# VectorE copies half of the shifted probabilities, and one unit is stored from a buffer of its own

### Which function is being tuned?

```python
B, C, H, W, P, G = 16, 256, 96, 96, 16, 8
pos  = resize(pos_embed, (1, c, h, w), 'bilinear')              # 64x64 to 96x96
q    = einsum('bchw,dc->bhwd', x + pos, q_w) + q_b              # per pixel
k, v = prototypes[0] @ k_w.T + k_b, prototypes[0] @ v_w.T + v_b # 16 prototypes
attn = softmax(einsum('bnc,pc->bnp', q, k) * c ** -0.5)         # 16 probabilities a pixel
out  = einsum('bnp,pc->bnc', attn, v)                           # as an image
out  = einsum('bchw,dc->bdhw', out, out_w) + out_b
dw   = conv3x3(out, dw_w, depthwise, padding='SAME')
out  = out + gelu(batchnorm(dw))
y    = out + x
return groupnorm(y, 8 groups, over c/8, h and w) * gn_g + gn_b  # float32, 16x256x96x96
```

### Which lines change?

VectorE now writes the second half of the rows of `Tlow` (`shift_second`, three copies a block), and ScalarE's three DMAs a block write the first half, one tile earlier. Unit 1 of an image is normalised into `staged`, a buffer of its own, so its place is loaded as soon as it is normalised. The other stores are issued one unit ahead of the reload of the unit before. GpSimd waits at unit 6 for the probabilities of the next image's last block. In the middle block of an image the first logits and their turn come later, and so does the VectorE addition behind them. The loops of SyncE and GpSimd are unrolled.

```diff
@@ -53,10 +53,13 @@
 T2_SECOND = (3, 3, 3)
 T2_THIRD = (3, 3, 4)
 T2_FOURTH = (4, 4, 5)
-FIRST_LOGITS = (0, 0, 0)
+FIRST_LOGITS = (0, 1, 0)
+STAGED = 1
+LAG = 1
+PAUSE = 6
 SECOND_LOGITS = (4, 4, 5)
-TURN = ((1, 5), (1, 5), (1, 6))
-SHIFT_AFTER = (3, 3, 4)
+TURN = ((1, 5), (3, 5), (1, 6))
+SHIFT_AFTER = (2, 2, 3)
 WT_SCALE = 256.0
 PLAIN_TOP = 16.0
 PACKED = 3
@@ -109,6 +112,7 @@
         bnw = sb("bnw", [P, 3, HALVES])
         mag = sb("mag", [P, 4, HALVES])
         l0c = sb("l0c", [P, 1])
+        staged = sb("staged", [P, HROWS * W])
 
 
         SL = HALVES * PIX
@@ -152,6 +156,7 @@
         exp_done, soft_step, probs_ready = sem("exp_done"), sem("soft_step"), sem("probs_ready")
         t2_done, t2_copied = sem("t2_done"), sem("t2_copied")
         low_in = [sem(f"low_in{k}") for k in range(2)]
+        shift_step, low_ready = sem("shift_step"), sem("low_ready")
         sq_done = sem("sq_done")
         tot_done, group_done, group_copied = sem("tot_done"), sem("group_done"), sem("group_copied")
         norm_done = sem("norm_done")
@@ -174,6 +179,10 @@
 
             r0, n, h = SPANS[u]
             return image(j)[:, h, r0:r0 + n, :].rearrange("p y x -> p (y x)")
+
+        def normalised(j, u):
+
+            return staged[:, :] if u == STAGED else place(j, u)
 
         def tile_of(k, n):
 
@@ -252,24 +261,39 @@
 
 
 
-            def store_and_reload(i, j, reload):
-
-                for q in range(STEPS):
-                    for u in (2 * q, 2 * q + 1):
-                        until(sp, norm_done, UNITS * (2 * i + j) + u + 1)
-                        sp.dma_start(unit(out, 2 * i + j, u), place(j, u)).then_inc(stored[j * UNITS + u], 16)
-                    for u in (2 * q, 2 * q + 1):
-                        if reload:
-                            until(sp, stored[j * UNITS + u], 16 * (i + 1))
-                            load(2 * i + j + 2, j, u)
-
-            store_and_reload(0, 0, True)
-            with sp.Fori(1, PAIRS - 1) as i:
-                store_and_reload(i - 1, 1, True)
-                store_and_reload(i, 0, True)
-            store_and_reload(PAIRS - 2, 1, True)
-            store_and_reload(PAIRS - 1, 0, False)
-            store_and_reload(PAIRS - 1, 1, False)
+            def store(i, j, u):
+                until(sp, norm_done, UNITS * (2 * i + j) + u + 1)
+                sp.dma_start(unit(out, 2 * i + j, u), normalised(j, u)).then_inc(stored[j * UNITS + u], 16)
+
+            def reload(i, j, u):
+                if u == STAGED:
+                    until(sp, norm_done, UNITS * (2 * i + j) + u + 1)
+                else:
+                    until(sp, stored[j * UNITS + u], 16 * (i + 1))
+                load(2 * i + j + 2, j, u)
+
+            def store_and_reload(i, j):
+
+                store(i, j, 0)
+                reload(i, j, STAGED)
+                reload(i, j, 0)
+                store(i, j, STAGED)
+                for u in range(2, UNITS):
+                    store(i, j, u)
+                    if u >= 2 + LAG:
+                        reload(i, j, u - LAG)
+                for u in range(UNITS - LAG, UNITS):
+                    reload(i, j, u)
+
+            def store_all(i, j):
+                for u in range(UNITS):
+                    store(i, j, u)
+
+            for i in range(PAIRS - 1):
+                for j in range(2):
+                    store_and_reload(i, j)
+            for j in range(2):
+                store_all(PAIRS - 1, j)
             for u in range(2 * UNITS):
                 sp.wait_ge(stored[u], 16 * PAIRS)
 
@@ -313,15 +337,14 @@
                 step(nc.gpsimd.tensor_tensor(aff[:, 4, :], par[:, GN_B, :], aff[:, 3, :], ALU.subtract))
                 for u in range(UNITS):
                     h = SPANS[u][2]
-                    at_u = place(j, u)
-                    nc.gpsimd.tensor_scalar(at_u, at_u, aff[:, 2, h:h + 1], aff[:, 4, h:h + 1],
+                    if u == PAUSE and b < B - 1:
+                        pool.wait_ge(probs_ready, BLOCKS * (b + 2))
+                    if u == STAGED:
+                        until(pool, stored[(1 - j) * UNITS + STAGED], 16 * ((b + 1) // 2))
+                    nc.gpsimd.tensor_scalar(normalised(j, u), place(j, u), aff[:, 2, h:h + 1], aff[:, 4, h:h + 1],
                                             ALU.mult, ALU.add).then_inc(norm_done, 1)
 
-            normalise(0, 0)
-            with pool.Fori(1, PAIRS - 1) as i:
-                normalise(2 * i - 1, 1)
-                normalise(2 * i, 0)
-            for b in (B - 3, B - 2, B - 1):
+            for b in range(B):
                 normalise(b, b % 2)
 
 
@@ -474,6 +497,7 @@
                 k1, n1 = (k, n - 1) if n else ((k - 1) % RING, COUNT[(k - 1) % BLOCKS] - 1)
                 if n == 0:
                     until(pe, low_in[k % 2], 48 * (RING // 2 * i + k // 2 + 1))
+                    until(pe, low_ready, RING * i + k + 1)
                 low_taps(k, n, 0)
                 if before:
                     until(pe, gelu_done, at)
@@ -568,12 +592,11 @@
                 act.wait_ge(sub_done, 2 * m + 2)
                 nc.scalar.activation(E[:, :, :], E[:, :, :], ACT.Exp).then_inc(exp_done, 1)
 
-            def shift_probs(t, kb, buf):
-
-
-                act.wait_ge(t2_copied, T2G * (t + 1))
+            def shift_first(t, kb, buf):
+
+                act.wait_ge(t2_copied, T2G * t + 2)
                 flat = T[2 * NP:3 * NP, buf, :, :].rearrange("p y x -> p (y x)")
-                n = (WINDOWS[kb] - 1) * TW
+                n = sum(GROUPS[kb][:2]) * TW - 2
                 for dx in range(3):
                     act.dma_start(Tlow[dx * NP:(dx + 1) * NP, buf, 0:n], flat[:, dx:n + dx]).then_inc(low_in[buf], 16)
 
@@ -616,7 +639,7 @@
 
             exponent(0)
             take_pos(2)
-            shift_probs(0, 0, 0)
+            shift_first(0, 0, 0)
 
             def body(i):
                 for k in range(RING):
@@ -630,7 +653,7 @@
                         gelu(k, n).then_inc(gelu_done, 1)
                         squares(i, k, SQUARES[kb][n])
                         if n == SHIFT_AFTER[kb] and fronted(t + 1):
-                            shift_probs(t + 1, (k + 1) % BLOCKS, (k + 1) % 2)
+                            shift_first(t + 1, (k + 1) % BLOCKS, (k + 1) % 2)
 
             passes(act, body)
             for n in (-2, -1):
@@ -817,6 +840,23 @@
                 nc.vector.tensor_copy(T[:, k % 2, first:first + rows, 2:2 + W],
                                       tr16[:, 0:rows * W].rearrange("p (y x) -> p y x", x=W)).then_inc(t2_copied, 1)
 
+            def shift_second(t, k):
+
+                kb, buf = k % BLOCKS, k % 2
+                first, end = sum(GROUPS[kb][:2]), WINDOWS[kb] - 1
+                dve.wait_ge(t2_copied, T2G * (t + 1))
+
+                def shifted(dx, top, src, row):
+                    n = (end - first) * TW - 2
+                    to, at = dx // 2 * 2 * NP, (first + row) * TW + dx
+                    window = T[src:src + top, buf, :, :].rearrange("p y x -> p (y x)")[:, at:at + n]
+                    return nc.vector.tensor_copy(Tlow[to:to + top, buf, first * TW:first * TW + n], window)
+
+                shifted(1, 2 * NP, 0, 1).then_inc(shift_step, 1)
+                shifted(2, NP, 2 * NP, 0)
+                dve.wait_ge(shift_step, t + 1)
+                shifted(0, NP, 2 * NP, 0).then_inc(low_ready, 1)
+
             def add_x(k, n, at):
 
                 dve.wait_ge(out_done, at + 1)
@@ -871,6 +911,7 @@
 
             for g in range(T2G):
                 copy_probs(0, 0, g, 0)
+            shift_second(0, 0)
 
             def body(i):
                 for k in range(RING):
@@ -893,6 +934,11 @@
                         if fronted(t + 1):
                             copy_probs(t + 1, (k + 1) % RING, g, PASS * i + BEFORE[k])
 
+                    def shift_ahead():
+
+                        if fronted(t + 1):
+                            shift_second(t + 1, (k + 1) % RING)
+
                     def finish_tile(n):
 
                         k1 = k if n >= 0 else (k - 1) % RING
@@ -900,7 +946,8 @@
                             add_x(k1, n if n >= 0 else COUNT[k1 % BLOCKS] + n, PASS * i + BEFORE[k] + n)
 
                     finish_tile(-2)
-                    front(add_l0, m, mb, 0)
+                    if kb != 1:
+                        front(add_l0, m, mb, 0)
                     ahead(sum_exp, t + 1)
                     ahead(invert_sum, t + 1)
                     finish_tile(-1)
@@ -910,6 +957,8 @@
                     ahead(high_again, t + 1, (k + 1) % BLOCKS)
                     if kb == 0 and begun:
                         sum_image(b, 1 - k // BLOCKS)
+                    if kb == 1:
+                        front(add_l0, m, mb, 0)
                     finish_tile(0)
                     if kb == 0 and begun:
                         take_means(b)
@@ -927,6 +976,7 @@
                     copy_ahead(3)
                     front(add_l0, m, mb, 1)
```

(1 more changed line is left out.)

### Where does the old version spend its time?

The page is one execution under the profiler, slowest core; times in us unless marked ns, Lnnn a source line. Parts: engine busy times, 40 slices in busy tenths (PEclk is TensorE's granted clock), DMA queues, the critical chain, the costliest instruction groups (busy, mean ns, idle before and its releaser), DMA issues.

```text
span 1235.2 us, 19586 instructions
## 1 busy us (share of the span) xinstructions
PE 983.6 (80%) x7200; PEld 378.7 (31%) x7200; DVE 743.3 (60%) x1515; ACT 809.6 (66%) x1152; POOL 348.8 (28%) x323
## 2 busy tenths in 40 slices
PE   5689798787968878797797878879787988878770
PEld 5433233222323322232232223323232322323220
DVE  2567667565756656575575657657565765656650
ACT  0058767586866767586585858668576866767770
POOL 2000512406051240604205060330506042060706
PEclk9889999898999989899898989989898998889995
DMA  9480487987878699687878879787897878789737
GB/s 341 159 309 12 147 291 255 284 291 248 293 266 284 250 301 295 227 299 234 299 250 297 291 241 293 242 303 263 293 304 240 292 248 300 251 292 303 266 110 306
DMA packets 62199, 323.36 MB, mean 262 GB/s; under 512 B 9120, under 2 KB 10400, under 8 KB 61856
## 3 DMA queue, kind: packets, MB, share of 16 engines
q1 hardware_dynamic: 57504, 307.42, 71.8%
q10 hardware_dynamic: 4608, 14.75, 5.8%
HBM read 156.40 MB, written 150.99 MB: 249 GB/s over the span
## 4 chain that ended last, share of the span: by engine, by line
issue 72%; POOL 24%; POOLq 3%
POOL ring L317 24%; POOLq L305 3%; POOL Tlow L284 0%; POOLq L73 0%; POOL ring L281 0%; POOL bnw L295 0%; POOLq L321 0%; POOL ring L279 0%; POOL bnw L292 0%; POOL bnw L297 0%; POOL T L288 0%; POOL ring L282 0%; POOL Z L285 0%; POOL T L289 0%; POOL A L280 0%
## 5 line engine op out<-in xcount | busy, mean ns | idle before, releaser
L615 ACT ACTIVATE acc_ps<-acc_ps,gb,gs 128x1024 f32<-128x1024 f32 (+1 forms) x288 | 335.4, 1165 | 329.3 <-PE acc_ps L460 211.9
L452 PE MATMUL acc_ps<-T,Wt 128*128 128x512 f16 (+1 forms) x1728 | 478.2, 406 | 1.2 <-DVE T L817 0.7
L834 DVE SCALAR_TENSOR_TENSOR ring<-acc_ps,ring 128x1024 f32<-128x1024 f32 (+1 forms) x288 | 347.1, 1205 | 61.4 <-PE acc_ps L467 59.5
L317 POOL TENSOR_SCALAR ring<-ring,aff 128x1536 f32<-128x1536 f32 x192 | 309.2, 1630 | 3.6 <-issue 3.6
L593 ACT ACTIVATE junk<-ring 128x1024 bf16<-128x1024 f32 (+1 forms) x288 | 298.5, 1037 | 0.9 <-DVE ring L834 0.9
L408 PE MATMUL lg_ps<-ring,A 128*32 128x384 f32 x1536 | 175.7, 583 | 114.6 <-DMA ring<-in_x 109.8
L307 POOL TENSOR_TENSOR aff<-gst 128x2 f32<-128x2 f32 x16 | 3.1, 195 | 861.1 <-DVE gst L848 861.1
L452 PEld LDWEIGHTS acc_ps<-T,Wt 128*128 128x128 f16 x1728 | 143.9, 98 | 291.3 <-issue 149.2
L460 PE MATMUL acc_ps<-Tlow,Wt 64*128 64x512 f16 x576 | 194.2, 406 | 28.1 <-DMA Tlow<-T 28.1
L467 PE MATMUL acc_ps<-T,Wt 64*128 64x512 f16 x576 | 183.1, 398 | 24.2 <-ACT acc_ps L615 23.6
L756 DVE TENSOR_TENSOR Ls<-lg_ps,L 128x384 f32<-128x384 f32 x96 | 53.6, 558 | 236.4 <-PE lg_ps L408 236.3
(11 more groups left out here) (106 smaller groups left out, 477.8 us busy)
## 6 DMA issues: line engine op xcount, KB each, us to landing
ring<-in_x SPq DMA_DIRECT2D x192, 768.0 KB, 6.2
out<-ring SPq DMA_DIRECT2D x192, 768.0 KB, 8.8
Tlow<-T ACTq DMA_DIRECT2D x48, 103.1 KB, 7.0
Tlow<-T ACTq DMA_DIRECT2D x48, 100.0 KB, 6.6
Tlow<-T ACTq DMA_DIRECT2D x48, 96.9 KB, 6.5
ring<-in_pos SPq DMA_DIRECT2D x1, 4096.0 KB, 15.4
ring<-in_kwT SPq DMA_DIRECT2D x1, 256.0 KB, 2.8
ring<-in_vwT SPq DMA_DIRECT2D x1, 256.0 KB, 3.0
```

Source lines behind the costliest of these rows:

```text
L317: nc.gpsimd.tensor_scalar(at_u, at_u, aff[:, 2, h:h + 1], aff[:, 4, h:h + 1], ALU.mult, ALU.add).then_inc(norm_done, 1)
L452: nc.tensor.matmul(acc, Wt[:, h * PASSES + dx, :], T[:, k % 2, 1 + y0:1 + y0 + rows, 1 + x0 + dx:1 + x0 + dx + cols], start=dx == 0 and no ...
L615: return nc.scalar.activation(flat, flat, ACT.Gelu, bias=gb[:, h:h + 1], scale=gs[:, h:h + 1])
L834: nc.vector.scalar_tensor_tensor(out=v, in0=acc.rearrange("p a (y x) -> p (a y) x", x=COLS)[:, 0:TILE_ROWS[k % BLOCKS], :], scalar=1.0, in ...
```

### What were the times without the change?

| | before |
|---|---|
| time, median of 3 (us) | 1229.62 (1226.11 to 1239.71) |
| profiled execution: own time, span (us) | 1237.07, 1235.2 |
| TensorE matmul busy (us, share) | 983.6 (80%) |
| VectorE busy | 743.3 (60%) |
| ScalarE busy | 809.6 (66%) |
| GpSimd busy | 348.8 (28%) |
| mean granted TensorE clock | 0.922 |
| HBM read, written (MB) | 156.40, 150.99 |

### What happened to the run time?

The edit saved 4.3% of the run time.

The changed kernel takes 1178.88 us (median of 4, 1178.29 to 1179.60) where before takes 1230.89 us (median of 4). The ratio is 0.957, with a 95% interval of 0.9515 to 0.9625. The profiled execution took 1178.29 us, its span is 1176.3 us and the mean granted clock of TensorE 0.946 (before: 1235.2 us and 0.922). The other three executions of after have a mean granted clock of 0.931 to 0.940 and nearly the same time, so how the gain splits between TensorE's busy and idle time is that of one execution.

What follows compares the result with a forecast made beforehand. The prediction took TensorE, busy 80% of the span and waiting mostly for data, as the bound: 1230 us less 83 us of waits plus 25 us for copies gives about 1172, set to 1168 us for the clock; range 1115 to 1222 us.

Steps and rivals of the forecast that it cites:

- the forecast side: Whole kernel: faster by over 1%, given a chance of 0.80, against 0.09 for within 1% and 0.11 for slower.
- all three of its terms: On TensorE's path: waits for x lose 65 us, waits for Tlow lose 18 us, VectorE's copies cost 25 us.
- Waits for x: TensorE before the logits: 109.8 us of waits lose about 60%, 65 us, as stores no longer hold up loads.
- Waits for the shifted rows: TensorE before the Tlow matmuls: waits lose some 18 of 28 us, with DMAs a tile earlier and half the bytes.
- The 144 copies: VectorE's copies into Tlow: 144 us of work, mostly beside TensorE's, with 25 us of it on the path.
- 1 us a copy: VectorE's copies into Tlow: estimated time for 1,600 elements, about 3 us a block and 144 us in all.
- 4 us on the clock: TensorE's granted clock, 0.922, rises a little with fewer gaps; this moved the forecast from 1172 to 1168 us.
- VectorE's addition: A copy delays the next tile's addition, whose buffer TensorE needs; 25 us of copy time put on the path.
- The floor: SyncE's DMA queue: 887 us of transfer, so an end below 1080 us is out of reach.
- Earlier issue of the DMAs: ScalarE's DMAs into Tlow start a tile earlier; with half the bytes, this takes some 18 us off TensorE's waits.

### Why was the prediction right, and where its terms were off?

The change has two parts. In the shifted rows' part VectorE writes half of the rows of `Tlow`. In the stores' part stores run a unit ahead, unit 1 has its own buffer, GpSimd pauses at unit 6, and the middle block's first logits come later.

**The main cause.** The change took away the late things that TensorE met in the second part of each image's period, and left the first part nearly as it was. From the start of an image's normalisation, TensorE comes after about 39 us to the logits that need the sixth unit of the new x, and it waits there or arrives just in time, in every kernel that was run (38.7 to 39.9 us on average). The table splits the period of an image at the start of these logits, in us, as means over 13 images of each trace:

| kernel | up to these logits | from there to the next image | of that busy | of that idle |
|---|---|---|---|---|
| before | 39.2 | 33.3 | 28.6 | 4.7 |
| the shifted rows' part alone | 38.7 | 31.9 | 28.7 | 3.2 |
| the stores' part alone | 39.9 | 30.4 | 28.6 | 1.7 |
| the whole change | 38.8 | 29.8 | 28.2 | 1.6 |
| the whole change without GpSimd's pause | 38.8 | 28.7 | 27.1 | 1.6 |

Of the 3.9 us an image that the whole change won, 3.5 us lie in the second part. There before waited 1.9 us for x (the late one at +64 us), 1.5 us for the shifted rows and 0.4 us for ScalarE; after waits for none of the three. With the shifted rows' part alone 2.4 us for x were left there, with the stores' part alone 0.7 us for the shifted rows. What was won in the first part was waited off again at +39 us.

**What the parts are worth.** Moving half of the shifted rows to VectorE brought the time to 0.974 of before by itself, and the stores' part to 0.982; the two multiply to the 0.957 of the whole change. The waits do not show this. The shifted rows' part alone brought the wait for them from 28.1 to 1.7 us, but the wait for x rose from 109.8 to 139.2 us. The stores' part alone brought x down to 69.9 us and the shifted rows up to 59.1 us. Each part made TensorE come sooner to what was still late in the first part of the image, and a wait there costs nothing more.

**The time.** The prediction said 1168 us with a range of 1115 to 1222 us; 1178.9 us was measured, in the range and on the forecast side. The sum was 83 us off TensorE's path against 25 us of cost. Its net of 58 us was near the measured 52 us, but all three of its terms were too high, two on the side of the gain and one on the side of the cost, and what TensorE gained at ScalarE and in its own busy time was left out or put low. That the net came out so near is in part luck.

**Waits for x, said to lose 65 us.** They lost 33.3 us (109.8 to 76.5 us). The argument, that a place turns over too slowly because its load waits for its pair's stores, held for the first load after an image and for the last ones: the wait of about 5.6 us some 18 us into each image is all but gone, and the last load of an image is issued at +59.3 instead of +67.1 us. It failed in between. The loads of the fifth and sixth unit need six stores and the loads before them on the same queue in either order: the sixth is issued at +31.7 instead of +32.4 us and takes 7.1 against 7.0 us to land. That is +38.8 against +39.4 us, and there TensorE now waits, some 4 us an image instead of 0.6 us. Putting unit 1 back in its own place, with the stores still a unit ahead, changed nothing (0.957), for the same reason: 1.7 us at the first logits were lost again 20 us later.

**Waits for the shifted rows, said to lose 18 of 28 us.** They lost 12.0 us in the whole change, and 26.4 us with the shifted rows' part alone. What is left in after, 16.1 us in 15 waits, is for VectorE in the first block after an image, 12 to 14 us into it, where its three copies run beside GpSimd's normalising. It lies in the first part of the image, so by the table it costs next to nothing: with unit 1 in its own place this wait was 8.7 us and the time the same.

**The 144 copies, said to cost 25 us of the path.** This was the step that was wrong. With the copies added to the kernel before and their output unused, the time was 0.998 of before (0.994 to 1.002), with 96 us more VectorE busy time. The prediction's 1 us a copy was also high: they take 0.76 us on average in after, and 0.54 to 0.56 us where GpSimd rests. VectorE had waited 236.3 us for the logits and 70.0 us for turned probabilities in before, so it had idle time for them; that the copies fell into just these waits is read from the sums, not followed copy by copy.

**What the sum left out.** TensorE's wait for ScalarE fell from 23.6 to 5.8 us. Its busy time fell from 983.6 to 961.6 us in the profiled execution, as its clock rose from 0.922 to 0.946; the prediction put 4 us on the clock. How much of these 22 us is the change's is uncertain: the other three executions of after had a clock of 0.931 to 0.940 at nearly the same time, and with unit 1 in its own place TensorE was busy 973.5 us at the same ratio. On the other side stand the new 17.8 us for VectorE's addition, which the prediction had named as a risk; they too lie in the first part of the image.

**The floor.** The prediction called an end below 1080 us out of reach for the DMA. Its own row gives 887 us of transfer, and nothing in it leads from 887 to 1080 us; no run tested the floor.

**Earlier issue of the DMAs.** The prediction gave two reasons for shorter waits, DMAs a tile earlier and half of their bytes. With the DMAs of the half rows issued as late as before, the kernel took 0.972 of before, the same as with the early issue (0.974). So the gain comes from the second half of the rows no longer going by DMA. Whether it is the smaller load on the DMA engines or the rows' earlier arrival was not told apart.

**GpSimd's pause**, on whose price the prediction was silent, costs time. Without it the whole change took 0.946 (0.940 to 0.951) instead of 0.957 (0.9515 to 0.9625) of before, each measured beside its own executions of before; with the shifted rows' part put back it took 1200.4 us without and 1213.6 us with the pause on one chip, a difference close to the noise. The pause protects four VectorE operations (2.2 instead of 6.7 us an image), but what they speed up ends in a longer wait for the same x at +39 us (3.8 us on average instead of 1.8 us). The logits behind it then take 2.46 instead of 1.65 us, because they run at half the clock more often, and that stands in the part of the image where nothing waits it off: 0.8 us of the 1 us an image that the pause costs. This is read from the two traces; no run changed the clock alone.

Open remains what in the stores' part gains. Unit 1's own buffer does not (0.957 with and without it); the order of the stores, the later logits in the middle block and the unrolled loops of SyncE and GpSimd were never taken apart. Open is also why the stores' part alone comes 0.7 us later to the logits at +39 us than before does; in its trace the sixth load took 8.3 us to land instead of 7.0 us.

### What carries over to other kernels?

When an engine waits in turn for several late things, find the one arrival in its period that no part of the change moves, here the sixth unit of x at +39 us. A wait taken away ahead of it comes back there, as a wait; only what gets shorter behind it is a gain. The sum of the waits does not tell the two apart: it rose by 3 us with a part that won 32 us. Work added to an engine that itself waits for the bottleneck can be free, 105 us of it here; adding it with its output unused shows that in one run. A pause that protects one engine pays only if what it speeds up lies where the time is not waited off again.

### What did the runs show of the hardware?

**A long wait can cost more than its length.** Two stretches of before that each hold 16 logits matmuls of the same shape (columns: stretch, us, busy us of PE, PEld, DVE, ACT and POOL, granted clock, DMA share, GB/s):

```profile
562.40:565.20 2.80, 2.79 (x17) 0.67 (x18) 0.00 (x0) 0.36 (x2) 0.00 (x0) 0.51 0.56 230
538.80:540.40 1.60, 1.54 (x17) 0.53 (x18) 0.00 (x0) 1.57 (x3) 0.00 (x0) 1.00 0.86 242
```

Behind a wait of 3.58 us they ran at half the clock, the 1.2 GHz level, and took 2.79 us; behind one of 1.54 us at the full 2.4 GHz level they took 1.50 us. The length of the one wait does not decide it alone. Of the 22 groups of such logits in before that stood behind a wait of more than 2 us, 21 took 2.77 to 2.79 us, but one took 1.50 us behind 3.23 us; in after it was 10 of 17 that took over 2.6 us; and in the trace of the stores' part alone some groups took 2.79 us with no wait just ahead of them.

**VectorE's copies beside GpSimd.** The same three copies into Tlow in after, first beside GpSimd's units of 1.62 us each, then with GpSimd idle:

```profile
553.28 4.63 DVE L853 COPY Tlow<-T 32x1498 f16<-32x1498 f16 x3
...
576.84 1.67 DVE L853 COPY Tlow<-T 32x1498 f16<-32x1498 f16 x3
```

Of the 144 copies 119 took at most 0.6 us, two 0.85 us and 23 took 1.85 to 1.87 us: a copy is either free or held up by some 1.3 us, and not slowed in proportion. The Trainium skill, page SBUF — State Buffer, section "SBUF: two separate sides", describes an exclusive lock on a port pair that VectorE's two-port modes share with GpSimd, held for a whole instruction. The trace agrees, in the two lengths of the copies and in that VectorE's additions of 1024 elements, which read PSUM and one SBUF operand, take 1.21 us on average both beside GpSimd's units and without them. It does not name the mode of a copy.
